# Weight stream in two half buffers, norms moved between the projections, and looser waits in the squaring chain of a transformer block

## What was changed

The weight buffer is treated as two halves, each with its own load and its own mark for when it comes free: the matmuls of a chunk run over the first four input groups for both output groups, then over the last four. Both results are cast after the last matmul. The same is done in the feed-forward stage. The l2 norm of q and the gates now stand behind the q projection, and the l2 norm of k behind the k projection. In the squaring chain the next squaring waits for the casts of the powers (`m_sqprev`) and no longer for the addition to Rt. The mixing step `mD` moves ahead of the update of the state S, which now uses `ps_o` in place of `ps_u`.

```diff
--- before.py
+++ after.py
@@ -520,29 +520,41 @@
 
         def project(b, wname, dst, zhist, cwofs):
             evs = []
-            mm = None
-            for mc in range(8):
-                if mc % 2 == 0:
-                    wdma = st("gpsimd", GLD, [state["wstr_free"]], [
-                        (lambda e, wname=wname, qq=mc // 2: e.dma_start(
-                            w_str[:], din[wname][:, 2048 * qq:2048 * (qq + 1)]))])
-                pp = (ps_p, ps_q)[mc % 2]
-                mm = st("tensor", PE, [wdma, state["m_h"], state["pspq_free"][mc % 2]], [
-                    (lambda e, g=g, m=mc, pp=pp: e.matmul(
-                        pp[:, 0:512],
-                        w_str[:, 256 * g + 128 * (m % 2): 256 * g + 128 * (m % 2) + 128],
-                        h_blk[:, 512 * g:512 * (g + 1)],
-                        start=(g == 0), stop=(g == 7)))
-                    for g in range(8)
-                ])
-                if mc % 2 == 1:
-                    state["wstr_free"] = mm
-                ev = st("scalar", ACT, [mm, state["z_free"]], [
-                    (lambda e, m=mc, pp=pp: e.copy(
-                        z_blk[:, 516 * m + 4: 516 * m + 516], pp[:, 0:512]))
-                ])
-                evs.append(ev)
-                state["pspq_free"][mc % 2] = ev
+            halves = [w_str[:, 0:1024], w_str[:, 1024:2048]]
+            hfree = [state["wstr_free"], state["wstr_free"]]
+            for qq in range(4):
+                dmas = []
+                for hb in range(2):
+                    dmas.append(st("gpsimd", GLD, [hfree[hb]], [
+                        (lambda e, wname=wname, qq=qq, hb=hb: e.dma_start(
+                            halves[hb], din[wname][:, 2048 * qq + 1024 * hb:
+                                                   2048 * qq + 1024 * (hb + 1)]))]))
+                mm = None
+                for hb in range(2):
+                    for mh in range(2):
+                        mc = 2 * qq + mh
+                        pp = (ps_p, ps_q)[mh]
+                        mm = st("tensor", PE, [dmas[hb], state["m_h"],
+                                               state["pspq_free"][mh]], [
+                            (lambda e, g=g, mh=mh, hb=hb, pp=pp: e.matmul(
+                                pp[:, 0:512],
+                                halves[hb][:, 256 * (g - 4 * hb) + 128 * mh:
+                                           256 * (g - 4 * hb) + 128 * mh + 128],
+                                h_blk[:, 512 * g:512 * (g + 1)],
+                                start=(g == 0), stop=(g == 7)))
+                            for g in range(4 * hb, 4 * hb + 4)
+                        ])
+                        if mh == 1:
+                            hfree[hb] = mm
+                for mh in range(2):
+                    mc = 2 * qq + mh
+                    pp = (ps_p, ps_q)[mh]
+                    ev = st("scalar", ACT, [mm, state["z_free"]], [
+                        (lambda e, m=mc, pp=pp: e.copy(
+                            z_blk[:, 516 * m + 4: 516 * m + 516], pp[:, 0:512]))
+                    ])
+                    evs.append(ev)
+                    state["pspq_free"][mh] = ev
             state["wstr_free"] = mm
             zv = z_blk[:].rearrange("p (g t) -> p g t", g=8)
             zhv = zhist[:].rearrange("p (g t) -> p g t", g=8)
@@ -620,14 +632,14 @@
             state["pso_free"] = marks[-1]
             return marks[-1]
 
-        def bgl_stage():
+        def bgl_stage(m_after):
             mm = st("tensor", PE, [state["m_h"], m_wbgl, state["psg_free"]], [
                 (lambda e, g=g: e.matmul(ps_g[0:20, 0:512], wbgl_sb[:, 20 * g:20 * (g + 1)],
                                          h_blk[:, 512 * g:512 * (g + 1)],
                                          start=(g == 0), stop=(g == 7)))
                 for g in range(8)
             ])
-            ev = st("scalar", ACT, [mm], [
+            ev = st("scalar", ACT, [mm, m_after], [
                 lambda e: e.copy(bglf_sb, ps_g[0:20, 0:512])])
             state["psg_free"] = ev
             tmm = st("tensor", PE, [ev, state["pstr_free"]], [
@@ -715,11 +727,11 @@
         for b in range(NB):
             ln_and_h(b, 0)
             m_q = project(b, "wq", qh_blk, zh_q, 0)
+            m_ql2 = l2norm(qh_blk, m_q)
+            m_bgl = bgl_stage(m_ql2)
             m_k = project(b, "wk", kh_blk, zh_k, 32)
+            m_kl2 = l2norm(kh_blk, m_k)
             m_v = project(b, "wv", v_blk, zh_v, 64)
-            m_bgl = bgl_stage()
-            m_ql2 = l2norm(qh_blk, m_q)
-            m_kl2 = l2norm(kh_blk, m_k)
 
             for n in range(NCB):
                 cofs = 128 * n
@@ -888,9 +900,10 @@
 
                 pcur = qcur = rcur = 0
                 m_chain = q1e
+                m_sqprev = q1e
                 for lev in range(1, 7):
                     pnx, qnx, rnx = 1 - pcur, 1 - qcur, 1 - rcur
-                    sq_mm = st("tensor", PE, [m_chain, state["pspq_free"][0],
+                    sq_mm = st("tensor", PE, [m_sqprev, state["pspq_free"][0],
                                               state["pspq_free"][1]], [
                         (lambda e, h=h, pc=pcur, qc=qcur: e.matmul(
                             ps_p[:, 128 * h:128 * (h + 1)],
@@ -914,7 +927,8 @@
                                                          ps_q[:, 0:512])),
                     ] if lev < 6 else []))
                     state["pspq_free"] = [sq_ev, sq_ev]
-                    pr_mm = st("tensor", PE, [sq_ev, state["psg_free"]], [
+                    m_sqprev = sq_ev
+                    pr_mm = st("tensor", PE, [sq_ev, m_chain, state["psg_free"]], [
                         (lambda e, h=h, pn=pnx, rc=rcur: e.matmul(
                             ps_g[:, 128 * h:128 * (h + 1)],
                             Pp[:, 512 * pn + 128 * h: 512 * pn + 128 * (h + 1)],
@@ -997,11 +1011,19 @@
                             u2_tm[:, 256 * h:256 * (h + 1)], start=False, stop=True))])
                 ])
 
+                mD = st("vector", DVE, [o_mm, mC], [
+                    (lambda e, h=h, n=n: e.scalar_tensor_tensor(
+                        mix_b2[:, 256 * h:256 * (h + 1)], ps_o[:, 256 * h:256 * (h + 1)],
+                        wg_t[:, 4 * n + h: 4 * n + h + 1],
+                        mix_s[:, 256 * h:256 * (h + 1)], ALU.mult, ALU.add))
+                    for h in range(4)
+                ])
+                state["pso_free"] = mD
                 m_supd = []
                 for dc in range(2):
-                    su_mm = st("tensor", PE, [u2_ev, e1, state["psu_free"]] + m_supd, [
-                        (lambda e, h=h, dc=dc, cofs=cofs: e.matmul(
-                            ps_u[:, 256 * h:256 * (h + 1)],
+                    su_mm = st("tensor", PE, [u2_ev, e1, state["pso_free"]] + m_supd, [
+                        (lambda e, h=h, dc=dc: e.matmul(
+                            ps_o[:, 256 * h:256 * (h + 1)],
                             ktm[:, 256 * h + 128 * dc: 256 * h + 128 * (dc + 1)],
                             u2_tm[:, 256 * h:256 * (h + 1)], start=True, stop=True))
                         for h in range(4)
@@ -1010,22 +1032,12 @@
                         (lambda e, dc=dc: e.tensor_tensor(
                             S_sb[:].rearrange("p (h d t) -> p h d t", h=4, d=2)[:, :, dc, :],
                             S_sb[:].rearrange("p (h d t) -> p h d t", h=4, d=2)[:, :, dc, :],
-                            ps_u[:, 0:1024].rearrange("p (h t) -> p h t", h=4),
+                            ps_o[:, 0:1024].rearrange("p (h t) -> p h t", h=4),
                             ALU.add))
                     ])
                     m_supd.append(su_ev)
-                    state["psu_free"] = su_ev
+                    state["pso_free"] = su_ev
                 state["m_S"] = m_supd[-1]
-
-                state["z_free"] = o_mm
-                mD = st("vector", DVE, [o_mm, mC], [
-                    (lambda e, h=h, n=n: e.scalar_tensor_tensor(
-                        mix_b2[:, 256 * h:256 * (h + 1)], ps_o[:, 256 * h:256 * (h + 1)],
-                        wg_t[:, 4 * n + h: 4 * n + h + 1],
-                        mix_s[:, 256 * h:256 * (h + 1)], ALU.mult, ALU.add))
-                    for h in range(4)
-                ])
-                state["pso_free"] = mD
                 _sqd = [sq_scr[:], mix_s[:, 0:256], mix_s[:, 256:512], mix_s[:, 512:768]]
                 mE = st("vector", DVE, [mD], [
                     (lambda e, h=h: e.scalar_tensor_tensor(
@@ -1054,44 +1066,56 @@
             ln_and_h(b, 1)
             ffn_srcs = [h_blk, qh_blk, kh_blk, y_blk]
             m_src_ready = state["m_h"]
+            halves = [w_str[:, 0:1024], w_str[:, 1024:2048]]
             for fi, wname in enumerate(("wf_w", "wf_a1", "wf_a2")):
                 src = ffn_srcs[fi]
                 dstbuf = ffn_srcs[fi + 1]
                 last_ev = None
...
```

(46 more changed lines are left out.)

## The program it belongs to

```python
def layer(x, c):                       # x: 8 x 2048 x 1024
    sa, ca, ga, sb, cb, gb = split6(silu(c) @ wmod)     # ga, gb clamped away from 0
    h = layernorm(x) * (1 + ca) + sa
    x = x + ga * attn(h)
    h = layernorm(x) * (1 + cb) + sb
    return x + gb * tanh(h @ weight @ aux_weight1 @ aux_weight2 + bias)

def attn(x):                           # 4 heads of 256, chunked delta rule
    q, k, v = (silu(causal_dwconv(x @ W, conv)) for W, conv in ((Wq, conv_q), (Wk, conv_k), (Wv, conv_v)))
    beta, w_global = sigmoid(x @ Wb), sigmoid(x @ Wg + bg)
    p = softmax((x @ Wl + bl) / exp(log_temp))
    q, k = l2norm(q), l2norm(k)
    A = (beta * k) @ k.T ;  T = inv(I + tril(A, -1)) ;  u = T @ (beta * v) ;  w = T @ (beta * k)
    for each chunk:
        u = u - w @ S
        o = q @ S + tril(q @ k.T) @ u
        S = S + k.T @ u
    mix = p0 * v + p1 * fir_short(v) + p2 * fir_long(v)
    o = w_global * o + (1 - w_global) * mix
    return rmsnorm(o) @ Wo
```

## Baseline

| what | value |
|---|---|
| time, median of 3 runs | 3163.03 us (3163.02 to 3168.1) |
| profiled execution, time | 3165.61 us |
| its span on the slowest core (of 8, 3149.7 to 3164.1) | 3164.1 us |
| TensorE matmul, busy | 1260.9 us (40%) |
| VectorE, busy | 1041.1 us (33%) |
| ScalarE, busy | 387.7 us (12%) |
| granted TensorE clock, mean | 0.66 |
| chain that ended last: PE, DVE, DMA, issue, ACT | 36%, 29%, 17%, 10%, 7% |
| block 0, feed-forward matmuls, start to end | 825.1 to 962.7 us |
| block 1, q projection, first matmul to last cast | 997.3 to 1038.3 us |
| block 1, end of q's silu to k's last cast | 1062.5 to 1092.8 us |
| block 1, gates after v's silu, then l2 norms of q and k | 1169.2 to 1176.3, 1176.4 to 1209.0 us |
| one ACT_TABLE_LOAD | 1.283 us |

### Profiler output for the unedited kernel

How to read it: one execution, slowest core, us unless ns; L and a number is a source line. 1 busy time by engine, 2 the same in 40 slices (tenths; PEclk the granted TensorE clock), 3 DMA queues, 4 the chain that set the end, 5 groups by cost and what they waited for, 6 DMA issues and landing times.

```text
span 3164.1 us, 15917 instructions; the slowest of 8 cores (3149.7 to 3164.1 us)
## 1 busy us (share of the span) xinstructions
PE 1260.9 (40%) x5156; PEld 563.5 (18%) x5208; DVE 1041.1 (33%) x1904; ACT 387.7 (12%) x527; POOL 70.3 (2%) x136
## 2 busy tenths in 40 slices
PE   1223434334454434444444434444344443334354
PEld 0001112222111111222211111222211111222211
DVE  0002434555101434555101244555201234555300
ACT  0001110000212120000212111000112111000111
POOL 0100000000000000000000000000000000000000
PEclk9998665665666665565676665565576775566676
DMA  7441110000122210000022210000022220000022
GB/s 171 71 71 27 33 20 0 1 0 1 22 44 54 41 26 0 1 1 0 13 47 53 40 33 0 0 1 1 7 47 54 40 40 0 0 1 0 1 40 60
DMA packets 24820, 83.88 MB, mean 27 GB/s; under 512 B 3548, under 2 KB 3967, under 8 KB 24614
## 3 DMA queue, kind: packets, MB, share of 16 engines
q0 software_dynamic: 18800, 65.13, 12.4%
q1 hardware_dynamic: 5942, 17.74, 1.6%
HBM read 139.60 MB, written 8.39 MB: 47 GB/s over the span
## 4 chain that ended last, share of the span: by engine, by line
PE 36%; DVE 29%; DMA 17%; issue 10%; ACT 7%; DVEq 0%; ACTq 0%; POOLq 0%; POOL 0%
DVE y_blk L561 6%; PE ps_p L1069 5%; DMA w_str<-wf_a 5%; DMA z_blk<-wmod 5%; PE ps_p L531 4%; PE ps_q L1069 4%; PE ps_q L531 3%; PE ps_o L699 3%; DVE Rt L926 2%; DVE Pp L910 2%; DMA w_str<-wf_w 2%; DMA w_str<-wq 2%; PE ps_g L918 2%; PE ps_p L895 2%; PE ps_o L602 2%
## 5 line engine op out<-in xcount | busy, mean ns | idle before, releaser
L531 PE MATMUL ps_p<-h_blk,w_str 128*128 128x512 bf16 x368 | 165.5, 622 | 330.9 <-ACT z_blk L541 103.5
L1088 DVE TENSOR_SCALAR y_blk<-y_blk,gates_fm 128x512 bf16<-128x512 bf16 x32 | 11.3, 353 | 603.8 <-ACT y_blk L1084 603.8
L561 DVE SCALAR_TENSOR_TENSOR y_blk<-z_blk,convw_sb,y_blk 128x512 bf16<-128x512 bf16 x288 | 194.0, 746 | 3.8
L531 PEld LDWEIGHTS ps_p<-h_blk,w_str 128*128 128x128 bf16 x384 | 49.6, 138 | 427.9 <-issue 427.9
L531 PE MATMUL ps_q<-h_blk,w_str 128*128 128x512 bf16 x384 | 121.8, 474 | 0.0
L918 PE MATMUL ps_g<-Rt,Pp 128*128 128x128 bf16 x384 | 56.2, 300 | 138.4 <-DVE Qp L913 123.3
L910 DVE CAST Pp<-ps_p 128x512 bf16<-128x512 f32 x96 | 66.4, 691 | 111.3 <-PE ps_q L902 97.9
L1069 PE MATMUL ps_p<-kh_blk,w_str 128*128 128x512 bf16 x128 | 57.1, 626 | 98.6 <-DMA w_str<-wf_a 98.6
L699 PE MATMUL ps_o<-wo_sb,ofm_sb 128*128 128x512 bf16 x252 | 86.3, 518 | 24.2 <-ACT ofm_sb L696 24.2
L502 PE MATMUL ps_tr<-eye_sb,y_blk 128*128 128x128 bf16 x256 | 32.3, 305 | 155.0 <-ACT y_blk L492 114.5
L1069 PE MATMUL ps_p<-qh_blk,w_str 128*128 128x512 bf16 x124 | 55.3, 618 | 95.9 <-DMA w_str<-wf_a 95.1
(11 more groups left out here) (222 smaller groups left out, 2263.9 us busy)
## 6 DMA issues: line engine op xcount, KB each, us to landing
w_str<-wf_a POOLq DMA_DIRECT2D x32, 512.0 KB, 5.1
z_blk<-wmod POOLq DMA_DIRECT2D x32, 384.0 KB, 4.4
x_tm<-x SPq DMA_DIRECT2D x1, 8192.0 KB, 30.9
w_str<-wq POOLq DMA_DIRECT2D x16, 512.0 KB, 5.0
w_str<-wk POOLq DMA_DIRECT2D x16, 512.0 KB, 5.1
w_str<-wv POOLq DMA_DIRECT2D x16, 512.0 KB, 5.0
w_str<-wf_w POOLq DMA_DIRECT2D x16, 512.0 KB, 5.1
out<-x_tm SPq DMA_DIRECT2D x4, 2048.0 KB, 6.6
```

Of the source, the lines that this page charges most:

```text
L531: (lambda e, g=g, m=mc, pp=pp: e.matmul(pp[:, 0:512], w_str[:, 256 * g + 128 * (m % 2): 256 * g + 128 * (m % 2) + 128], h_blk[:, 512 * g:5 ...
L561: (lambda e, g=g, j=j: e.scalar_tensor_tensor(y_blk[:, 512 * g:512 * (g + 1)], z_blk[:, 516 * g + j + 1: 516 * g + j + 513], convw_sb[:, c ...
```

## A guess before measuring

The prediction took the feed-forward stage and projections to be bound by their one weight buffer, load and matmuls taking turns. Terms: 149 + 40 - 18 + 92 - 5 - 26 + 40 = 272 us gained; forecast 2888 us, between 2825 and 2955.

## Timing with the edit

New time over old: 0.9428, so faster.

The changed kernel takes 2983.32 us (median of 8 runs, 2979.71 to 2987.01) beside 3163.91 us for the kernel before, in runs of the same session: ratio 0.9428, 95% interval 0.9418 to 0.9438. It is 181 us faster. The forecast was a gain of 272 us and a time of 2888 us (3163 less 272 would be 2891), with a range from 2825 to 2955 that doesn't hold the result.

The account below looks back on a forecast made before the run.

Parts of the forecast that it names:

- Half loads estimated at 3.7 us: Weight stream: a 256 KB load takes 3.7 us, 4.25 with issue and waking; two in a row take 8.5.
- Feed-forward stages 149 us shorter: Feed-forward stage of twelve chunks: about 100 us in place of 137.6, 149 us gained over four blocks.
- 40 from q: The q projection falls from 42 to 32 us with half loads: 40 us gained.
- 18 lost on k and v: k and v projections: first chunk no longer hidden under the convolution, 32 against 30 us, 18 us lost.
- 21 on table loads: Norms between the projections add about five table loads of 1.28 us per block, 26 us lost in all.
- 40 back from gates and first copies: Gate stage (some 7 us) hides under k's first chunk, first transposes' copies (3 us) under v's activation: 40 us gained.
- Squaring chain 92 us: Squaring no longer waits for the addition to Rt: a level takes 2.95 us, not 4.1; 92 us gained.
- End of a chunk 0.3 us longer: State update now waits for the mixing on VectorE: 0.3 us per chunk, 5 us lost.
- The way it would end slower: Half loads as long as whole ones, additions still holding up squarings through VectorE's order: about 3200 us; chance of slower 0.04.

## Looking back

### Why the prediction was wrong: right in direction and mechanism, too large in three sizes

The main cause of the gain is the weight stream in half loads: the matmuls of one half run while the other half is loaded. With whole-buffer loads put back alone, the kernel takes 1.0048 of the time before instead of 0.9428, so all of the 181 us and more hang on the stream. The feed-forward products fell from 546.9 to 444.9 us. The second cause is the squaring chain, 73 us net when its wait alone is put back. The parts, each put back alone, don't add up to 181 (stream 196, squaring chain 73, end of a chunk 0, norms -45 us), because they depend on each other: the move of the norms costs 74 us of the projection stage with whole loads (967.9 against 894.4) and 45 us of the kernel with half loads.

The forecast was 91 us too large. The stage sums of the mean core show 86 of these: 47 in the feed-forward products, 15 in the projection stage and 24 in the chunks of the delta rule.

The terms of the sum, one by one:

- *Half loads estimated at 3.7 us, 4.25 with issue and waking, two of them in series.* Right: 3.8 us, and 4.39 from load to load. A load waits until all earlier ones on its counter have landed; with a counter of its own for each half the kernel took 0.8991 of the time before, 138 us less: so it was the series that set the pace, as forecast, and not the transfer. The Trainium skill, "DMA: Bandwidth & Descriptors", section "Anatomy of one DMA — SWDGE (gpsimd) path", gives each such transfer a fixed part of about 2.0 us. The trace agrees in kind: 3.8, 4.4 and 5.1 us for 256, 384 and 512 KB point to about 2.5 us at no size, an estimate along a straight line.
- *Feed-forward stages 149 us shorter (100 us each).* This is the step that failed most: the gain was 102 us, at 111 us a stage. The estimate let the loads follow each other through all twelve chunks. In the kernel the first load of each product waits for the mark of the last matmul of the product before, so the stream drains at every border: 7.48 and 7.39 us from load to load in the mean instead of 4.39. With the marks of the two halves kept from one product to the next, the feed-forward products took 23.5 us less and the kernel 27. Another 12 us are the 4.39 in place of 4.25 (22 loads, four blocks), 3 that the stage was shorter before on the mean core than in the block that was read, and 7 a slip of the forecast: twelve rounds of its own 8.5 us are 102 us, not 100.
- *Projections: 40 from q, 18 lost on k and v, 21 on table loads (the other 5 of its 26 us fall into the chunks), 40 back from gates and first copies.* 26 us came in place of 41. q gave 31 (136.3 us in place of 167.4). The gates were not all hidden: their product of 3.5 us per block stands in TensorE's queue ahead of k. What the sum didn't ask is what the stream would give with the norms where they were: with them put back the kernel took 0.9286 of the time before, 45 us less. The move of the norms is a loss that the stream's gain covers. The table loads cost about what was forecast where they were measured, in 8 of the 20: k's and v's convolution with silu went from 22.8 to 24.3 us a block, for one load of 1.283 us each. The Trainium skill, "ScalarE: Activation LUTs", section "What ACT_TABLE_LOAD costs", counts 2.66 us for a switch, a drain included. Here the measurement differs: the function starts 0.01 us after the load, and each load made the stretch 1.45 us longer, not 2.66.
- *Squaring chain 92 us.* Right: 5.41 us per chunk, 87 us; a level takes 2.98 us where 2.95 were forecast.
- *End of a chunk 0.3 us longer, 5 us.* Mis-sized: 1.58 us, 25 us. The update of S behind the mixing, which the forecast had in mind, is 0.5 us of it with the dense squaring chain (seen with the old order at the end of a chunk put back) and 0.8 with the old chain; the rest, 0.8 to 1.1 us, comes with the squaring chain and TensorE's clock, which the sum didn't hold. Before, the output product behind the squaring chain had a granted clock of 1.00 (2.4 GHz) in the chunk looked at, after the change 0.50 (1.2 GHz). With the old order put back it stays at 0.50, with the squaring chain put back it is 1.00 again; over all chunks the mean was 0.91 before, 0.60 after, 0.55 and 0.88. So the faster chain itself takes back part of its gain: 86 us gross, 73 net. The 0.5 us of the order didn't count in the end: with the old order the kernel took 0.9426, as much as with the new, since the product with Wo ahead of the next squaring chain then ran at a clock of 0.65 in place of 0.74.
- *The way it would end slower* (half loads as long as whole ones, additions still in the way) didn't come about: 3.8 against 5.1 us, 2.98 against 4.08.

Left open: what in the faster chain keeps the clock at its low level behind it (that it is denser, or that it is shorter, no run tells apart), and why the order at the end of a chunk changes the clock of the product with Wo. Kept marks and two counters were run one by one and not together.

### What to carry to other kernels

When a buffer is split for overlap, follow the marks across the borders of loops and stages, and across the counter of the loads: here the re-armed mark cost 27 us and the shared counter 138 us, each taken away alone, where the squaring chain gained 73. Judge a move of work (here the norms) against the kernel with the rest of the change in place; it cost 45 us that the good parts covered. Forecast a stream by its steady pitch (4.39 us here) plus a drain at each border (3 us here).

### What the runs showed of the hardware

A stretch of small matmuls that got denser was followed by a lower clock, not a higher one. TensorE was busy 39% of the squaring chain before (9.28 of 24.00 us) and 45% after (8.55 of 19.00), at a mean granted clock of 0.53 and 0.54 (one chunk of each; 40% and 47% over all chunks and cores). Behind it the output product took more than 2 us in 19% of the chunks before and in 80% after.

Two weight loads of 256 KB in flight at once slowed each other little: 3.89 us in the median and 4.09 in the mean with two counters, 3.78 and 3.79 us with one.
